# Preparing the first chunk of an attention stage: where the queries, the values and the output weights are made, and in which PSUM bank

## The diff under test

The queries of chunk 0 are written to `Q` in one operation on ACT (high) and one on DVE (low), 128 rows each. In the attention stage ACT then places them into `Qbd` by eight operations with a scale of one or zero for each row (`side`), first those of the first pair, then the rest, so that `Qbd` of chunk 0 needs no zeros from POOL. The values of chunk 0 (all of them) and the output weights are made by PE at the start of the attention stage, ahead of the first scores, and copied by ACT after the first exponential. Fillers: 5 for 10 at the end of the convolution stage; none for 12 ahead of the first scores and 8 for 2 behind them in the attention stage; 8 for 14 ahead of the first scores in the masked attention stage. The values of later chunks are made in bank `z0` instead of `z1`, with the waits that belong to it.

```diff
@@ -409,7 +408,7 @@
                     path.centre_o(pe, centre, gate_ps[:, 1, W // 2:])
-                    keys.project(pe, centre, (conv_ps[:, 0], conv_ps[:, 1]), gate_ps[:, 0], gate_ps[:, 1])
+                    keys.project_keys(pe, (conv_ps[:, 0], conv_ps[:, 1]))
                 if earlier:
...
@@ -428,7 +427,7 @@
                 if not later:
-                    keep_warm(pe, g, fc_ps[:], 10)
+                    keep_warm(pe, g, fc_ps[:], 5)
...
@@ -496,9 +495,7 @@
             chunks(body)
-            act.wait_ge(keys.q_zeroed, 1)
-            keys.copy_first_q(act, keys.Qbd, mean_ps)
-            keys.copy(act, gate_ps[:, 0], gate_ps[:, 1])
+            keys.copy_q(act, keys.Q, mean_ps[:], 0)
             path.copy_o(act, gate_ps[:, 1, W // 2:])
...
@@ -578,7 +575,7 @@
             keys.heads(dve, ident)
-            keys.low_first_q(dve, keys.Qbd, mean_ps)
+            keys.low_q(dve, keys.Q, mean_ps[:], 0)
...
@@ -605,8 +602,8 @@
-        self.Qbd = None if spread else sb("Qbd", [P, 2, BC, 2, S], F32R)
-        self.q_zeroed, self.q_ready, self.q_high, self.q_copied = sem("q_zeroed"), sem("q_ready"), sem("q_high"), sem("q_copied")
+        self.Q, self.side = None if spread else sb("Q", [P, 2, BC, S], F32R), sb("side", [P, 2])
+        self.q_ready, self.q_high, self.q_copied, self.first_placed = sem("q_ready"), sem("q_high"), sem("q_copied"), sem("first_placed")
         if masked:
...
@@ -664,22 +658,27 @@
-    def project(self, pe, centre, k_banks, out_bank, v_bank):
+    def project_keys(self, pe, k_banks):
         pe.wait_ge(self.weights, 16 * self.loads)
...
+    def project_out(self, pe, centre, out_bank):
         pe.matmul(out_bank[:, 0:D], self.w_qkvo[:, 3], centre[:], start=True, stop=True)
         pe.matmul(out_bank[:, D:D + 1], centre[:], self.bias[:, 3:4], start=True, stop=True).then_inc(self.out_ready, 1)
+
+    def project(self, pe, centre, k_banks, out_bank, v_bank):
+        self.project_keys(pe, k_banks)
+        self.project_out(pe, centre, out_bank)
         self.project_v(pe, v_bank, 0, 0)
...
-    def copy_first_q(self, act, Qbd, bank):
-        act.wait_ge(self.q_ready, 1)
-        for i in range(self.QUARTERS):
-            rows = self.rows(i)
-            act.activation(Qbd[rows, 1, :, i % 2], bank[rows, :].rearrange("p (b s) -> p b s", s=S), ACT.Identity,
-                           bias=self.bias[rows, 0:1]).then_inc(self.q_high, 1)
+    def place_first(self, act, Qbd, Q):
+        for at in (slice(0, 2), slice(2, BC)):
+            for part, done in ((1, self.q_high), (0, self.q_copied)):
+                act.wait_ge(done, 1)
+                for a in range(2):
+                    act.activation(Qbd[:, part, at, a], Q[:, part, at].bitcast(F32), ACT.Identity, scale=self.side[:, a:a + 1]).then_inc(self.first_placed, 1)
...
@@ -690,7 +689,8 @@
     def copy_whole_v(self, act, bank, n, u):
-        act.wait_ge(self.v_whole_ready, n)
+        act.wait_ge(self.ones_filled, 2)
+        act.wait_ge(self.v_whole_ready, n + 1)
         for b in range(2):
...
@@ -706,26 +706,22 @@
         self.copy_v(act, v_bank, 0, 0, 0)
+        self.copy_out(act, out_bank)
+
+    def copy_out(self, act, out_bank):
         act.wait_ge(self.out_ready, 1)
...
-    def low_first_q(self, dve, Qbd, bank):
-        for i in range(self.QUARTERS):
-            rows = self.rows(i)
-            dve.wait_ge(self.q_high, i + 1)
-            dve.scalar_tensor_tensor(Qbd[rows, 0, :, i % 2], bank[rows, :].rearrange("p (b s) -> p b s", s=S), self.bias[rows, 0:1],
-                                     Qbd[rows, 1, :, i % 2].bitcast(F32), ALU.add, ALU.subtract).then_inc(self.q_copied, 1)
-
     def low_q(self, dve, Q, bank, n):
-        dve.wait_ge(self.q_high, self.QUARTERS + n)
+        dve.wait_ge(self.q_high, n + 1)
         dve.scalar_tensor_tensor(Q[:, 0], bank.rearrange("p (b s) -> p b s", s=S), self.bias[:, 0:1],
...
         for part, done in ((1, self.q_high), (0, self.q_copied)):
-            pool.wait_ge(done, self.QUARTERS + n)
+            pool.wait_ge(done, n + 1)
             for i in range(self.QUARTERS):
...
@@ -743,6 +739,7 @@
         dve.tensor_reduce(self.own[:], ident[:].rearrange("p (k h d) -> p h k d", k=4, d=DH), AX_XY, ALU.add).then_inc(self.own_ready, 1)
+        dve.tensor_reduce(self.side[:], ident[:].rearrange("p (t a x) -> p a t x", t=2, a=2), AX_XY, ALU.add).then_inc(self.own_ready, 1)
         if self.masked:
...
@@ -785,9 +782,9 @@
         Kbd = keys.Kbd if keys.spread_early else sb("Kbd", [P, BUFS, H // 4, 2, BC, S], F32R)
-        early_q = keys.Qbd is not None
-        Qbd = [keys.Qbd if early_q and u == 0 else sb(f"Qbd{u}", [P, 2, BC, 2, S], F32R) for u in range(BUFS)]
-        Q = sb("Q", [P, 2, BC, S], F32R) if chunk_count > 1 else None
+        early_q = keys.Q is not None
+        Qbd = [sb(f"Qbd{u}", [P, 2, BC, 2, S], F32R) for u in range(BUFS)]
+        Q = keys.Q if early_q else sb("Q", [P, 2, BC, S], F32R)
         E = sb("E", [P, 2, H, S])
...
@@ -818,7 +815,6 @@
         LAST = chunk_count - 1
-        V_AT = 1 if LAST else 0
...
@@ -847,10 +843,7 @@
             def reload(n):
-                if n == 2:
-                    sp.wait_ge(v_ready[1], 1)
-                else:
-                    sp.wait_ge(keys.v_whole_ready, n - 2)
+                sp.wait_ge(keys.v_whole_ready, n - 1)
                 sp.dma_start(C[:, n % 2], w["ctxT"][:, bass.ds(n * W, W)]).then_inc(c_loaded[n % 2], 16)
...
@@ -893,8 +886,8 @@
                         pe.wait_ge(k_spread[u], (loads(n, u) - (0 if u else 16)) * H)
-                    else:
-                        pe.wait_ge(q_copied, keys.QUARTERS)
+                if pr < 2 and not inside(n, -1):
+                    pe.wait_ge(keys.first_placed, 4 * pr + 4)
                 if not inside(n, -1):
...
@@ -928,9 +921,9 @@
                 pe.wait_ge(pt_copied, (n * PAIRS + pr) * 2 + 2)
-                if inside(n, -1) and pr == 0:
-                    pe.wait_ge(keys.v_whole_copied, 4 * n)
-                if not inside(n, -1) and pr == 2:
+                if LAST and pr == 0:
+                    pe.wait_ge(keys.v_whole_copied, 4 * n + 4)
+                if not LAST and pr == 2:
                     pe.wait_ge(v_copied[1], 4)
...
@@ -960,33 +953,31 @@
                     if inside(n, -1) and norm.has(n - 2):
-                        if n == 1:
-                            pe.wait_ge(v_copied[1], 4)
                         norm.variance(pe, n - 2)
                     if n == 0 and inside(n, 1):
-                        pe.wait_ge(k_copied, n + 2)
+                        pe.wait_ge(keys.v_whole_copied, 4)
                         keys.project_q(pe, g, z1[:], n + 1)
                     if inside(n, -1) and inside(n, 2):
-                        pe.wait_ge(q_copied, keys.QUARTERS + n + 1)
+                        pe.wait_ge(q_copied, n + 2)
                         keys.project_k(pe, z1[:], n + 2, u)
-                if pr == V_AT and n == 0:
+                if pr == 0 and not LAST:
                     keys.project_v(pe, z0, 1, u)
                 if pr == 1 and inside(n, 1):
-                    pe.wait_ge(q_copied, keys.QUARTERS + n + 1)
-                    if inside(n, -1) and inside(n, 2):
-                        pe.wait_ge(k_copied, n + 3)
-                    keys.project_whole_v(pe, z1, 1 - u)
+                    if not inside(n, -1):
+                        pe.wait_ge(keys.out_copied, 2)
+                    elif norm.has(n - 2):
+                        pe.wait_ge(norm.logvar_ready, norm.count(n - 2))
+                    keys.project_whole_v(pe, z0, 1 - u)
                 if pr == 2 and inside(n, -1):
-                    if norm.has(n - 2):
+                    if inside(n, 1):
+                        pe.wait_ge(keys.v_whole_copied, 4 * n + 8)
+                    elif norm.has(n - 2):
                         pe.wait_ge(norm.logvar_ready, norm.count(n - 2))
-                    else:
-                        pe.wait_ge(v_copied[1], 4)
                     project_o(n - 1)
                 if pr == 2 and n == 0 and inside(n, 2):
-                    pe.wait_ge(keys.v_whole_copied, 4)
+                    pe.wait_ge(q_copied, n + 2)
                     keys.project_k(pe, z1[:], n + 2, u)
                 if pr == 3 and inside(n, 2):
-                    pe.wait_ge(keys.v_whole_copied, 4 * n + 4)
                     pe.wait_ge(k_copied, n + 3)
...
@@ -1018,11 +1009,15 @@
                 pe.wait_ge(keys.mask_ready, 3)
-            pe.wait_ge(v_copied[0], 4)
-            pe.wait_ge(keys.out_copied, 2)
-            keep_warm(pe, g, o_ps[:], 12 if early_q else 14)
+            if LAST:
+                keys.project_whole_v(pe, z1, 0)
+                keys.project_out(pe, g["centre"], z0[:])
+            else:
+                pe.wait_ge(v_copied[0], 4)
+                pe.wait_ge(keys.out_copied, 2)
+                keep_warm(pe, g, o_ps[:], 8)
             scores(0, 0, 0)
-            keep_warm(pe, g, o_ps[:], 2)
```

(30 more changed lines are left out.)

## What the kernel has to compute

```python
def _L0_xattn_ref(v, k, q, wq, bq, wk, bk, wv, bv, wo, bo):
    D_MODEL = 128
    NUM_HEADS = 16
    DEPTH = D_MODEL // NUM_HEADS
    ...
    qh = _split_heads(q @ wq + bq, B)
    kh = _split_heads(k @ wk + bk, B)
    vh = _split_heads(v @ wv + bv, B)
    logits = jnp.einsum('bhqd,bhkd->bhqk', qh, kh) / jnp.sqrt(jnp.float32(DEPTH))
    weights = jax.nn.softmax(logits, axis=-1)
    attn = jnp.einsum('bhqk,bhkd->bhqd', weights, vh)
    concat = attn.transpose(0, 2, 1, 3).reshape(B, S, D_MODEL)
    return concat @ wo + bo
...
x = _layernorm(x + _L0_xattn_ref(ctx_1024, ctx_1024, x, ...), axis=-1)
```

## Baseline

| | |
|---|---|
| median of 3 runs | 628.24 us (613.04 to 661.44) |
| the profiled execution, its own time | 612.22 us |
| its span on the slowest core | 610.2 us (cores 605.1 to 610.2 us) |
| granted TensorE clock, mean by core | 0.988 to 0.997 |
| PE / PEld / DVE / ACT / POOL busy | 92% / 64% / 63% / 53% / 37% |
| first scores matmul of the attention stage | 139.31 us |
| first scores matmul of the masked attention stage | 513.66 us |

### One profiled run, no edit

One profiled execution on the slowest core, in us unless ns is written; L12 is line 12 of the kernel. 1 busy time (PEld: TensorE's weight loads), 2 busy tenths in 40 slices (PEclk: granted clock), 3 DMA queues, 4 the chain that ended last, 5 costly groups with the idle time before them and its releaser, 6 DMA issues. The chain is left out here.

```text
span 610.2 us, 11698 instructions; the slowest of 8 cores (605.1 to 610.2 us)
## 1 busy us (share of the span) xinstructions
PE 558.7 (92%) x4732; PEld 392.8 (64%) x4732; DVE 382.5 (63%) x708; ACT 326.0 (53%) x532; POOL 225.5 (37%) x221
## 2 busy tenths in 40 slices
PE   5899999987999999998999898998999996989996
PEld 3677777745777777776566453554478773655774
DVE  1655554578777778783488847999666424514554
ACT  3277767773777786774456337000044615646665
POOL 1446669814412333300055252122523003543643
PEclk9999999999999999998999999999899999989999
DMA  8910000002232221200000024000000000200000
GB/s 219 305 56 2 0 1 1 0 10 37 57 61 48 45 45 31 35 1 2 1 1 1 0 66 145 1 1 0 1 3 3 2 2 4 88 1 1 1 1 18
DMA packets 9733, 19.79 MB, mean 32 GB/s; under 512 B 4112, under 2 KB 5904, under 8 KB 8784
## 3 DMA queue, kind: packets, MB, share of 16 engines
q1 hardware_dynamic: 9680, 19.04, 12.1%
HBM read 15.11 MB, written 0.26 MB: 25 GB/s over the span
## 5 line engine op out<-in xcount | busy, mean ns | idle before, releaser
L731 POOL CAST s_Qbd<-s_Q 32x512 fp32r<-32x512 f32 x56 | 34.0, 607 | 74.0 <-ACT s_Q L686 71.0
L1129 DVE TENSOR_REDUCE s_top<-s_s_ps 128x16 f32<-128x1024 f32 x36 | 44.0, 1223 | 25.2 <-PE s_s_ps L907 18.4
L1058 ACT ACTIVATE s_E<-s_E 128x1024 f32<-128x1024 f32 x36 | 38.1, 1057 | 38.1 <-DVE s_E L1131 37.9
L941 PEld LDWEIGHTS s_o_ps<-s_Vbd,s_PT 128*64 128x64 f32 x1152 | 36.5, 138 | 16.8 <-ACT s_PT L1091 9.9
L1131 DVE TENSOR_TENSOR s_E<-s_s_ps,s_top 128x1024 f32<-128x1024 f32 x36 | 44.1, 1224 | 1.2
L1373 POOL TENSOR_TENSOR s_h<-s_u,s_a 128x512 f32<-128x512 f32 x16 | 20.2, 1282 | 62.3 <-ACT s_u L1342 62.3
L907 PE MATMUL s_s_ps<-s_Kbd,s_Qbd 64*128 64x256 f32 x432 | 35.6, 296 | 8.1 <-DVE s_E L1131 6.4
L941 PE MATMUL s_o_ps<-s_Vbd,s_PT 128*64 128x18 f32 x1152 | 40.1, 212 | 2.3 <-ACT s_PT L1091 2.2
L1091 ACT COPY s_PT<-s_t_ps 128x512 f32<-128x512 f32 x72 | 38.2, 583 | 6.3 <-PE s_t_ps L923 6.0
L2446 ACT ACTIVATE s_share<-s_E 128x128 f32<-128x128 f32 (+7 forms) x8 | 5.5, 694 | 66.1 <-DVE s_E L2574 66.1
L923 PE MATMUL s_t_ps<-ident,s_E 128*128 128x128 f32 x288 | 39.1, 279 | 0.0
(11 more groups left out here) (486 smaller groups left out, 1453.6 us busy)
## 6 DMA issues: line engine op xcount, KB each, us to landing
s_Kbd<-s_K SPq DMA_DIRECT2D x112, 32.0 KB
s_C<-in_ctxT SPq DMA_DIRECT2D x9, 256.0 KB, 3.6
others<-in_xT SPq DMA_DIRECT2D x1, 1792.0 KB, 12.8
s_raw_experts<-in_s_gate SPq DMA_DIRECT2D x1, 1280.0 KB, 7.5
s_raw_experts<-in_s_up SPq DMA_DIRECT2D x1, 1280.0 KB, 11.3
s_raw_experts<-in_s_down SPq DMA_DIRECT2D x1, 1280.0 KB, 6.0
s_w_down<-in_s_down SPq DMA_DIRECT2D x1, 1024.0 KB, 10.8
s_raw_experts<-in_s_gate SPq DMA_DIRECT2D x1, 1024.0 KB, 13.4
```

The costliest lines, as they stand in the source:

```text
L731: pool.tensor_copy(Qbd[rows, part, :, i % 2], Q[rows, part].bitcast(F32)).then_inc(placed, 1)
L941: mm = pe.matmul(o_ps[b * S:(b + 1) * S, hp * 2 * DV:(hp + 1) * 2 * DV], PT[:, tile * 4 + b * 2 + c, a * S:(a + 1) * S], Vbd[:, u, 2 * pr ...
L1058: act.activation(E[:, pr % 2], E[:, pr % 2], ACT.Exp, scale=DH ** -0.5).then_inc(exp_ready, 1)
L1129: dve.tensor_reduce(top[:, e], s, AX_X, ALU.max).then_inc(top_ready, 1)
```

## A guess before measuring

Two stage starts and the steady chunks were each taken as bound by something else. Terms 2.3 + 1.5 + 0.7 + 2.0 + 2.2 = 8.7 us off 612.2 us gave about 604 us; predicted 604.5 us, range 599 to 615 us.

## Timing with the edit

Run time went down by 1.1%.

The changed kernel is faster by 1.1%: the ratio to the kernel before is 0.9889 (95% interval 0.9846 to 0.9931). The median of its runs is 610.09 us (605.74 to 615.08 us, 4 runs) against 620.64 us (612.95 to 661.44 us, 4 runs). Some executions of both kernels, the profiled one of the changed kernel among them (615.08 us, cores 0 and 1), ran with cores of one die at a lower clock, and the ratio leaves those out. What is left is about 606.2 against 613.0 us, 6.8 us less.

What follows compares the result with a forecast made beforehand.

Steps and rivals of the forecast that it cites:

- The end of the convolution stage: Barrier waiting for four low quarters on DVE: one copy each on ACT and DVE instead takes 2.3 us off.
- The attention stage's start: Values and output weights replace twelve fillers: scores start 2.2 us earlier, less 0.7 us at 1.2 GHz, 1.5 us off.
- The second pair of chunk 0: In the attention stage's first chunk, PE makes one set of values fewer there: 0.7 us off.
- The steady chunks: PE's five waits of 0.5 us for the low keys go by using the other bank: 2.0 of 2.5 us off.
- The masked stage: Masked attention stage's start: first scores near 511.1 us, 2.5 us off, less up to 0.5 on ACT; 2.2 us counted.
- The way to the other side: First chunk: PE stays at 1.2 GHz, ACT's placing delays exponentials 3 us; about 616 us, or 625 and more; slower 0.04.

## Review

### Why the prediction was right in direction and too large

The main cause of the outcome is that three stage starts got shorter, above all by the new handling of the queries. A copy of a quarter of the rows costs ACT and DVE as much as one of all 128 rows: four on each cost 2.79 and 3.08 us, one on each costs 0.69 and 0.75 us. With the masked stage's start alone put back to quarters behind POOL's zeros, that stage took 39.37 instead of 37.20 us. With the values and output weights alone put back into the convolution stage, the next stage still started 1.79 of the 2.46 us sooner, so those 1.79 us are the queries' too, and the other 0.67 us the work that left ACT. Fewer fillers alone moved nothing there (5.72 us with and without). The third piece is the attention stage's start, where values and weights stand in the place of twelve fillers and the first scores come 1.3 us sooner at the least. The shares are 2.46, 1.3 and 2.16 us, 5.9 us in all, and what the rest of the change gave (1.4 us) and took (1.6 us) about cancels. The kernel took 0.9889 of its time before, 6.8 us less; by the interval of the ratio it is anything from 4.2 to 9.4 us, so the whole time alone does not speak against 8.7 us, and it is the stretches that show which terms failed.

Point by point:

- **The end of the convolution stage**, predicted 2.3 us sooner by replacing four copies of 32 rows on ACT and DVE by one each, as the barrier was said to wait for DVE's fourth, done at 133.03 us on core 3: the size was right, 2.46 us, but only half of the path was seen. On that core DVE had one more operation behind it, to 133.81 us, and ACT, which copied the values and weights behind its own quarters, was done at 133.83 us:

```profile
133.06 0.75 DVE L584 TENSOR_SCALAR others<-s_y_ps,s_y_bias 128x512 f32<-128x512 f32 x1
...
133.44 0.39 ACT L2026 COPY s_w_o<-s_gate_ps 128x256 f32<-128x256 f32 x1
```

  So the two ended together, and either would have held the barrier. With those copies put back on ACT the gain is 1.79 us, so 2.46 us needed them moved as well, for which the prediction counted nothing.
- **The attention stage's start**, predicted 1.5 us sooner, as the values and weights would take the fillers' place at 1.2 GHz and the scores would be slowed by it: the size was in the middle, the reasoning about the clock was wrong. On cores 2 to 7 of the changed kernel all of it ran at a granted clock of 1.00; PE had idled only 1.28 us at the barrier. In the kernel before, four cores of eight ran most of their fillers at 1.2 GHz (first scores at 4.0 to 4.5 us) and four at 2.4 GHz (at 2.75 us). The prediction read one core, of the slow kind, and took its 4.3 us for all. The first scores, 1.44 us into the stage, came sooner than the 2.1 us that it reckoned with. The gain was 2.9 us on cores of that kind, 1.3 us on the others.
- **The second pair of chunk 0**, predicted 0.7 us shorter without its half of the values: right, 0.78 us. But it was given back, with more: the stretch into chunk 1 grew by 1.6 us. This is a step that the prediction left out. Chunk 1's first scores need 16 transfers that spread its keys; the row starts when POOL has filled two tiles with zeros, 5.3 us into the stage, and takes 10.84 us before and after. It does not move when chunk 0 gets faster. With the two zero fills in the other order, and nothing else changed, the transfers started 1.7 us sooner, 1.3 us came back, and the kernel took 602.95 us, 0.982 of the time before (0.9766 to 0.9874; this overlaps the interval of the changed kernel, so the 1.3 us rest on the stretch). Before the change the row had landed 0.9 us ahead of need (last issue by 151.20 us, landed at 152.93 us, scores at 153.85 us).
- **The steady chunks**, predicted 2.0 us of the 2.5 us for which PE waited for the low keys: the term that failed most. It was worth 0.63 us. With the bank alone put back the stretch grew by 0.70 us and the waits of 0.5 us returned. Behind that wait lay another: the product with the values needs ACT's copy of the transposed block, which had ended only 0.20 us before it. With the values early, PE stands 0.33 us for that copy instead, five times, so that 1.7 of the 2.5 us of waiting stayed.
- **The masked stage**, predicted 2.2 us shorter: right, 2.16 us.
- **The way to the other side**, that PE with fewer fillers stays at 1.2 GHz: it did not happen here, but it is real. With the filler counts alone changed in the old kernel, the granted clock was 0.56 and 0.59 in the first and the second 4 us of the stage on one core, and nothing was gained. The changed kernel escapes it as real matmuls take the fillers' place at once and PE idles only 1.28 us at the barrier, for 2.88 us before. With those matmuls moved away, PE idled 3.47 us, the clock fell to 0.51 and 0.7 us was lost.

Summed, the left-out step (1.6 us) and the steady chunks (1.4 us too much) make 3.0 us, which leaves 5.7 of the 8.7 us. On cores whose fillers had run at 1.2 GHz the start gave 1.6 us more, 7.3 us. The 6.8 us measured lie between the two.

The profile named POOL's placing of chunk 1's queries as what ended the new wait of 0.9 us on core 7:

```profile
137.17 10.83 SPq L837 DMA_DIRECT2D s_Kbd<-s_K  x16
...
143.67 5.27 POOL L727 CAST s_Qbd<-s_Q 32x512 fp32r<-32x512 f32 x8 [4.77 <-ACT s_Q L685]
...
149.80 0.80 PEld L900 LDWEIGHTS s_s_ps<-s_Kbd,s_Qbd 64*128 64x128 f32 x12 [1.07 <-POOL s_Qbd L727]
```

POOL had ended at 148.94 us, 0.9 us ahead. With its placing cut short by 1.7 us the time from the 4th to the 5th exponential was 4.86 us, for 4.88 us. The transfers' last issue ended at 148.00 us and the last of them landed at 149.74 us, 0.09 us before PE's matmuls of the scores (149.83 us). The Trainium skill, page "DMA: Bandwidth & Descriptors", section "Anatomy of one DMA — SWDGE (gpsimd) path", gives a transfer about 2.0 us of fixed cost for setup and completion, fitted on transfers that GpSimd issues; these, issued by SyncE, lie on either side of it, as the last landed 1.7 us after the end of its issue and 2.4 us after the start.

Of the fillers at 1.2 GHz the Trainium skill, page "TensorE: Matmul & The Clock Gate", section "Wait — 56ns, not 53.3ns?", says that matmuls of 512 columns then start 426.7 ns apart. The trace agrees: twelve took 4.34 us on a core where most were at that level, and those started 0.43 us apart.

The path attention stage took 1.7 us less on five of eight cores in the one profiled execution of the changed kernel. In the traces of all kernels here, the cores that took 146.37 us never fell to 1.2 GHz in that stage, those at 148.06 us did once, and those at 149.6 to 149.8 us twice. What stays open is why some cores fall more often than others in a stage that nothing touched.

### What to carry to other kernels

Before counting a wait as gain, look at what ends next behind it: a wait of 0.50 us with 0.20 us of slack on the next operand is worth 0.2 us each time at most (0.14 us a chunk here). When a stage's start gets faster, list what starts at fixed times after the barrier (zero fills, rows of transfers) and when the second piece of work needs it; the order of two fills was worth 1.3 us here. And read a stage's start on several cores, since the clock level there can differ from core to core.

### What the runs showed of the hardware

- ACT's copy of 32 rows of 512 elements took 0.70 us, that of 128 rows 0.69 us; on DVE 0.77 and 0.75 us.
- With the same program, the same fillers behind the same barrier and 2.88 us of idling, four cores were granted 1.2 GHz for most of the next 3.5 us and four 2.4 GHz. After 1.28 us of idling cores 2 to 7 of the changed kernel all kept 2.4 GHz. After 3.47 us of idling on core 7 the granted clock was 0.51 in the next 3.5 us, and all eight cores of that kernel lost about 0.7 us.
- Sixteen transfers of 32 KB in one row took 10.83 or 10.84 us to issue, before the change and in each variant in which they were read. The last landed 1.7 to 1.8 us after its issue had ended.
- One fall to 1.2 GHz cost the path attention stage 1.7 us: 146.37, 148.06 and 149.6 to 149.8 us with none, one and two.
